# Attention heads in pairs on two row tiles, wider score stores, and an earlier estimate of the mean

### What is the reference?

```python
y = conv1d(x, K) + b                                   # 64 x 252 x 128, 5 taps
h = relu((y - mean(y)) * (gamma * rsqrt(var(y) + 1e-5)) + beta)   # mean, var over batch and time
z = layernorm(h)
q, k, v = z @ Wq + bq, z @ Wk + bk, z @ Wv + bv        # 8 heads of 16
p = pos_emb @ Wp + bp                                  # 511 positions
bd = rel_shift((q + bias_v) @ p.T)[..., :252] * scale  # row t is shifted by t
attn = softmax((q + bias_u) @ k.T * scale + bd)
h = h + (attn @ v) @ Wo + bo
out = h + layernorm(h)
```

### What does the change do?

- Heads go in pairs: an even head's stack has rows 0 to 63, the odd one's 64 to 127, with 4 rows for each of the 16 dimensions instead of 6 (three parts and, in `p_stack`, the bias rows). Each buffer of `q_stack` and `k_stack` now holds two heads.
- Halves of heads are taken in the order (even, first), (odd, first), (even, second), (odd, second). The position matmuls of a step stand between the two score matmuls instead of behind the transpositions, and read the other head's rows.
- Position scores are copied and stored 272 columns wide instead of 267.
- A skewed load goes out behind the first store of the next half instead of the second; key and query stacks go out behind other stores than before, the queries sooner.
- Chunk 0 is loaded ahead of the own frames; the mean is estimated before the frames are transposed; chunk 0's lags follow the first convolved pair. ScalarE's first copy of a convolution result waits for three bias loads (`vec_loaded`) and no longer for all 15 small weights.
- Residual, projection and moments of the first two quarters come before the last steps of attention.

```diff
@@ -16,11 +16,11 @@
 
 QUERY_SLOTS = (HIGH, HIGH, LOW)
 KEY_SLOTS = (HIGH, LOW, HIGH)
-STACK = 96
+STACK = 64
 
 
 BIAS_ROW = 3
-STEP = 6
+STEP = 4
 QUERIES, KEYS = 0, 1
 Q_SLOTS, K_SLOTS = 3, 2
 
@@ -62,10 +62,12 @@
         self.GROUPS = self.TP // self.WIN
         self.WROWS = self.WIN * self.B
         self.WCOLS = self.T + self.WIN - 1
+        self.STORED = 272
         self.PITCH = 288
         self.CHUNK = 4
         assert self.D == PARTS and self.H * self.DK == self.D and self.T == 252 and self.B == 8 and self.ALL == 64
-        assert self.WROWS == PARTS and self.SHIFT >= 0 and (self.WROWS - 1) * self.PITCH + self.WCOLS <= self.group_step()
+        assert self.WROWS == PARTS and self.SHIFT >= 0 and self.WCOLS <= self.STORED
+        assert (self.WROWS - 1) * self.PITCH + self.STORED <= self.group_step()
 
     def group_step(self):
         return self.WROWS * self.PITCH - self.WIN
@@ -89,10 +91,10 @@
         bv_rows = sb("bv_rows", [PARTS, s.D])
         bo_rows = sb("bo_rows", [PARTS, s.D])
         biases = sb("biases", [PARTS, 7])
-        p_stack = sb("p_stack", [STACK, s.H, s.PW], F32R)
-
-        q_stack = sb("q_stack", [STACK, Q_SLOTS, s.TP, s.B], F32R)
-        k_stack = sb("k_stack", [STACK, K_SLOTS, s.B, s.TP], F32R)
+        p_stack = sb("p_stack", [PARTS, s.H // 2, s.PW], F32R)
+
+        q_stack = sb("q_stack", [PARTS, Q_SLOTS, s.TP, s.B], F32R)
+        k_stack = sb("k_stack", [PARTS, K_SLOTS, s.B, s.TP], F32R)
         with ExitStack() as early:
             stats_block(nc, s, early, x_rest, x_own, tok_w, tok_b, tok_gamma, tok_beta, pos_emb, wq, bq, wk, bk, wv, bv, wp,
                         bp, bias_u, bias_v, wo, bo, w_qkv, w_heads, biases, wo_sb, bv_rows, bo_rows, ident, eps, y, norm, p_stack, q_stack, k_stack)
...
@@ -248,18 +258,18 @@
               .then_inc(raw_loaded[i % SLOTS], 16)
 
         sp.dma_start(w_in[:, :], tok_w).then_inc(w_loaded, 16)
+        load_chunk(0)
         for part in range(2):
             b = s.B // 2 * part
             sp.dma_start(x_in[:, s.B * part:s.B * (part + 1), :],
                          dram(x_own, b * s.S * s.D, [[s.D, PARTS], [PARTS * s.D, s.B], [1, s.D]]))\
               .then_inc(own_loaded[part], 16)
             if part == 0:
-                load_chunk(0)
+                for i, v in enumerate((tok_b, tok_gamma, tok_beta)):
+                    sp.dma_start(vec[:, i:i + 1], v.rearrange("(p a) -> p a", a=1)).then_inc(vec_loaded, 16)
         sp.dma_start(edge_in[:, :, :].rearrange("p t c -> p (t c)"),
                      dram(x_rest, (s.S - HALO) * s.D, [[s.S * s.D, s.OTHERS], [1, 2 * HALO * s.D]])).then_inc(edges_loaded, 16)
         load_chunk(1)
-        for i, v in enumerate((tok_b, tok_gamma, tok_beta)):
-            sp.dma_start(vec[:, i:i + 1], v.rearrange("(p a) -> p a", a=1)).then_inc(weights_loaded, 16)
         for dst, w in ((w_qkv[:, 0, :], wq), (w_qkv[:, 1, :], wk), (w_qkv[:, 2, :], wv), (wp_sb[:, :], wp),
                        (wo_sb[:, :], wo)):
             sp.dma_start(dst, w).then_inc(weights_loaded, 16)
...
@@ -391,13 +402,14 @@
             last.then_inc(edge_ready, 1)
 
         pe.wait_ge(w_copied, 2)
+        estimate_mean()
         transpose_x(0)
         for n in range(s.PAIRS):
             if n + 1 < s.PAIRS:
                 transpose_x(n + 1)
             convolve(n)
             if n == 0:
-                estimate_mean()
+                add_lags(0, range(SIZES[0]))
 
         pe.wait_ge(pos_loaded, 64)
         pe.wait_ge(x_low_cut, s.PAIRS)
@@ -407,7 +419,6 @@
                                     start=True, stop=True, is_transpose=True)
         last.then_inc(pos_transposed, 1)
         turn_edges()
-        add_lags(0, range(SIZES[0]))
         pe.wait_ge(weights_turned, 3)
         pe.wait_ge(pos_copied, 1)
         nc.tensor.matmul(y_p[1][:, 0:s.P], wp_heads[:, :], pos_t[:, 0:s.P], start=True, stop=True).then_inc(pos_projected, 1)
@@ -458,7 +469,7 @@
         def copy_y(n):
             act.wait_ge(y_ready, n + 1)
             if n == 0:
-                act.wait_ge(weights_loaded, 16 * 15)
+                act.wait_ge(vec_loaded, 16 * 3)
             nc.scalar.activation(y[:, s.NT * n:s.NT * (n + 1)], y_p[n % 2][:, 0:s.NT], ACT.Identity, bias=vec[:, 0:1])\
               .then_inc(y_copied, 1)
 
@@ -479,22 +490,22 @@
         nc.scalar.activation(w_t[:, 4, :], y_p[1][:, 0:PARTS], ACT.Copy).then_inc(w_copied, 1)
         act.wait_ge(w_copied, 2)
         nc.scalar.activation(w_parts[:, HIGH, :, :], w_t[:, :, :], ACT.Copy).then_inc(w_cut, 1)
-        copy_x(0)
-        copy_x(1)
-        copy_y(0)
         act.wait_ge(m_ready, 1)
         part = 1.0 / (PARTS * SIZES[0])
         nc.scalar.activation(m_rows[:, :], gram_p[0][:, 0:s.D], ACT.Copy, scale=part).then_inc(m_copied, 1)
         nc.scalar.activation(totals[:, 1:2], gram_p[0][:, s.D:s.D + 1], ACT.Copy, scale=part).then_inc(m_copied, 1)
+        copy_x(0)
+        copy_x(1)
+        high_part(0)
+        copy_y(0)
+        high_part(1)
         for n in range(2, s.PAIRS):
             copy_x(n)
             copy_y(n - 1)
-        high_part(0)
         copy_y(s.PAIRS - 1)
         act.wait_ge(pos_transposed, 1)
         nc.scalar.activation(pos_t[:, 0:s.P], x_tp[1][:, 0:s.P], ACT.Copy).then_inc(pos_copied, 1)
         copy_edges()
-        high_part(1)
         act.wait_ge(pos_projected, 1)
         nc.scalar.activation(pos_f[:, s.SHIFT:s.PW], y_p[1][:, 0:s.PW - s.SHIFT], ACT.Identity, bias=biases[:, 2:3])\
           .then_inc(pos_biased, 1)
@@ -547,23 +558,26 @@
             nc.vector.tensor_tensor(x_t[:, n % 2, LOW, :], x_tp[n % 2][:, :], x_t[:, n % 2, HIGH, :].bitcast(F32),
                                     ALU.subtract).then_inc(x_low_cut, 1)
 
+        dve.wait_ge(raw_loaded[0], 16)
+        sum_steps(0, first_sum[:, :], first_summed)
         dve.wait_ge(w_cut, 1)
         nc.vector.tensor_tensor(w_parts[:, LOW, :, :], w_t[:, :, :], w_parts[:, HIGH, :, :].bitcast(F32), ALU.subtract)\
           .then_inc(w_cut, 1)
         cut_x(0)
-        dve.wait_ge(raw_loaded[0], 16)
-        sum_steps(0, first_sum[:, :], first_summed)
-        for n in range(1, s.PAIRS):
-            cut_x(n)
+        cut_x(1)
+        low_part(0)
+        sum_steps(0, sums[:, 0, :], summed)
         dve.wait_ge(edges_loaded, 16)
         dve.wait_ge(m_copied, 1)
         nc.vector.tensor_tensor(edge_in[:, :, :], edge_in[:, :, :],
                                 m_rows[0:s.OTHERS, :].unsqueeze(1).to_broadcast([s.OTHERS, 2 * HALO, s.D]), ALU.subtract)\
           .then_inc(edges_centred, 1)
-        low_part(0)
-        sum_steps(0, sums[:, 0, :], summed)
+        for n in range(2, s.PAIRS):
+            cut_x(n)
+        low_part(1)
         nc.vector.memset(pos_f[:, 0:s.SHIFT], 0.0).then_inc(pos_padded, 1)
-        dve.wait_ge(weights_loaded, 16 * 15)
+        dve.wait_ge(vec_loaded, 16 * 3)
+        dve.wait_ge(weights_loaded, 16 * 12)
 
         nc.vector.tensor_scalar(biases[:, 5:6], biases[:, 0:1], biases[:, 3:4], s.SCALE, ALU.add, ALU.mult)\
           .then_inc(bias_step, 1)
@@ -576,7 +590,6 @@
           .then_inc(bias_step, 1)
         dve.wait_ge(bias_step, 4)
         nc.vector.tensor_scalar(by_head[:, :], by_head[:, :], biases[:, 6:7], None, ALU.mult).then_inc(by_head_ready, 1)
-        low_part(1)
         sum_steps(1, sums[:, 1, :], summed)
 
         dve.wait_ge(edge_ready, 1)
...
@@ -850,7 +864,7 @@
     ALL_GROUPS = s.H * s.GROUPS
     RAW_SLOTS = 6
     RAW_BANKS = 3
-    BUFFERS = 2
+    BUFFERS = 4
     E_SLOTS = 3
     QUARTERS = 4
     LAST = QUARTERS - 1
@@ -858,13 +872,16 @@
     DVE_COPIES = N - s.B
     EW = s.TP
     VALUES_AFTER = range(8, FIRST, 4)
-    RESIDUAL_BESIDE = (N - s.B, N - s.B + 3, N - s.B + 5)
+    RESIDUAL_BESIDE = (N - 10, N - 8, N - 6)
+    LAST_ADDED = (N // 2 - 5, N // 2 - 4, N // 2 - 1, N // 2)
+    MOMENTS_BESIDE = (N - 3, N - 1)
+    PROJECT_BESIDE = (N - 5, N - 3, N + 3)
     KEYS_OF = (PARTS, s.T - PARTS)
     OUT_ROWS = (((0, s.TT),), ((0, 112), (112, s.T - s.TT)))
     with ExitStack() as ctx:
         sb, ps, sem = opener(nc, ctx)
-        raw_sb = sb("raw_sb", [s.WROWS, RAW_SLOTS, s.CHUNK, s.WCOLS])
-        bd = sb("bd", [s.TT, BUFFERS, 2, s.B, s.T])
+        raw_sb = sb("raw_sb", [s.WROWS, RAW_SLOTS, s.CHUNK, s.STORED])
+        bd = sb("bd", [s.TT, BUFFERS, s.B, s.T])
         x_neg = sb("x_neg", [s.TT, 2, 2, s.T])
         neg_max = sb("neg_max", [s.TT, 2, 2])
         e_sb = sb("e_sb", [s.TT, E_SLOTS, 2, EW])
@@ -890,7 +907,7 @@
         raw_by_dve = sem("raw_by_dve")
         raw_stored = [sem(f"raw_stored{i}") for i in range(RAW_SLOTS)]
 
-        bd_loaded = [[sem(f"bd_loaded{i}_{f}") for f in range(QUARTERS)] for i in range(BUFFERS)]
+        bd_loaded = [[sem(f"bd_loaded{i}_{f}") for f in range(2)] for i in range(BUFFERS)]
         v_projected = sem("v_projected")
         v_copied = sem("v_copied")
         s_ready = sem("s_ready")
@@ -916,10 +933,14 @@
```

(140 more changed lines are left out.)

### Where does the old version spend its time?

One profiled execution on the slowest core, in us unless ns is written; L12 is line 12 of the kernel. 1 busy time (PEld: TensorE's weight loads), 2 busy tenths in 40 slices (PEclk: granted clock), 3 DMA queues, 4 the chain that ended last, 5 costly groups with the idle time before them and its releaser, 6 DMA issues.

```text
span 368.0 us, 5586 instructions; the slowest of 8 cores (356.3 to 368.0 us)
## 1 busy us (share of the span) xinstructions
PE 314.5 (85%) x1763; PEld 256.8 (70%) x1763; DVE 227.1 (62%) x581; ACT 162.3 (44%) x463; POOL 131.8 (36%) x92
## 2 busy tenths in 40 slices
PE   1939899899999996597574999989989999999970
PEld 1727688688888885455453888768878888888760
DVE  0304997996994004667533677737777777785453
ACT  3122417303030002686262766637767777654523
POOL 0019368116990000415032444424434444454300
PEclk9987999999999998569965999969999999999995
DMA  7830252055011000005999699995999899970004
GB/s 193 264 51 5 67 196 95 0 178 180 0 43 45 4 0 3 1 0 166 252 238 292 201 246 258 269 257 154 227 288 271 250 283 255 269 229 2 0 3 112
DMA packets 44619, 53.77 MB, mean 146 GB/s; under 512 B 4247, under 2 KB 42486, under 8 KB 43182
## 3 DMA queue, kind: packets, MB, share of 16 engines
q1 hardware_dynamic: 44590, 53.41, 53.7%
HBM read 27.76 MB, written 18.53 MB: 126 GB/s over the span
## 4 chain that ended last, share of the span: by engine, by line
PE 32%; DMA 13%; SPq 3%; DVE 2%; ACT 2%; issue 1%; ACTq 0%; DVEq 0%
PE o_p L1093 14%; PE s_p L1051 8%; DMA q_stack<-parts 6%; PE e_p L1075 6%; DMA scratch_scores<-raw_sb 4%; PE raw_p L1041 3%; DMA bd<-scratch_scores 3%; SPq L977 1%; SPq L117 1%; PE raw_p L1105 1%; ACT raw_sb L1147 1%; ACT h_sb L1181 1%; DVE stats L1228 1%; PE raw_p L1112 1%; DVE y L1223 0%
## 5 line engine op out<-in xcount | busy, mean ns | idle before, releaser
L1029 POOL TENSOR_TENSOR e_sb<-e_sb,inverse 128x504 f32<-128x504 f32 x64 | 65.7, 1027 | 107.8 <-DVE inverse L1197 107.8
L364 PE MATMUL gram_p<-x_parts 128*128 128x512 f32 x336 | 83.6, 357 | 2.8 <-DVE x_parts L541 2.8
L364 PEld LDWEIGHTS gram_p<-x_parts 128*128 128x128 f32 x336 | 62.7, 188 | 12.9 <-DVE x_parts L541 3.9
L1154 ACT ACTIVATE e_sb<-x_neg,neg_max 128x252 f32<-128x252 f32 x128 | 63.4, 501 | 17.9 <-DVE neg_max L1207 16.1
L1093 PE MATMUL o_p<-e_t,v_sb 128*32 128x128 f32 x512 | 70.4, 283 | 1.0 <-DVE y L1223 1.0
L1093 PEld LDWEIGHTS o_p<-e_t,v_sb 128*32 128x32 f32 x512 | 52.2, 112 | 11.5 <-issue 4.5
L1207 DVE CUSTOM_DVE_ANT_0 x_neg<-s_p,bd 128x252 f32<-128x252 f32 x128 | 48.3, 415 | 18.1 <-DMA bd<-scratch_scores 12.5
L305 POOL TENSOR_TENSOR x_raw<-x_raw,m_rows 128x3200 f32<-128x3200 f32 (+2 forms) x6 | 39.7, 6626 | 54.5 <-DMA x_raw<-in_x_rest 29.4
L1147 ACT ACTIVATE raw_sb<-raw_p 128x267 f32<-128x267 f32 x112 | 38.1, 391 | 46.2 <-PE raw_p L1041 46.1
L1051 PE MATMUL s_p<-k_stack,q_stack 96*128 96x256 f32 x128 | 48.6, 464 | 3.1 <-DMA k_stack<-parts 2.8
L947 DVE COPY e_t<-e_p 128x512 f32<-128x512 f32 x56 | 38.5, 687 | 15.8 <-PE o_p L1093 14.6
(11 more groups left out here) (172 smaller groups left out, 302.4 us busy)
## 6 DMA issues: line engine op xcount, KB each, us to landing
scratch_scores<-raw_sb SPq DMA_DIRECT2D x32, 534.0 KB, 7.6
bd<-scratch_scores SPq DMA_DIRECT2D x32, 504.0 KB, 7.5
x_raw<-in_x_rest SPq DMA_DIRECT2D x4, 1600.0 KB, 7.8
q_stack<-parts SPq DMA_DIRECT2D x24, 128.0 KB, 6.0
k_stack<-parts SPq DMA_DIRECT2D x24, 128.0 KB, 5.8
x_raw<-in_x_rest SPq DMA_DIRECT2D x1, 1536.0 KB, 15.0
x_in<-in_x_own SPq DMA_DIRECT2D x2, 512.0 KB, 10.7
x_raw<-in_x_rest SPq DMA_DIRECT2D x1, 768.0 KB, 8.9
```

What stands on the lines that cost most here:

```text
L364: nc.tensor.matmul(gram_p[bank][:, 0:2 * lags * s.D], high, data[:, t + lag:t + lag + lags, :, :].rearrange("p t a c -> p (t a c)"), start ...
L1029: nc.gpsimd.tensor_tensor(data, data, inverse[:, n % E_SLOTS, :].unsqueeze(2).to_broadcast([s.TT, 2, s.T]), ALU.mult).then_inc(normed, 1)
L1154: nc.scalar.activation(e_sb[:, n % E_SLOTS, a, 0:s.T], x_neg[:, n % 2, a, :], ACT.Exp, scale=-1.0, bias=neg_max[:, n % 2, a:a + 1], accum_ ...
```

### What were the times without the change?

| | before |
|---|---|
| measured, median of 3 | 366.43 us (366.35 to 368.84) |
| the profiled execution's own time | 369.9 us |
| its span on the slowest core (3) | 368.0 us |
| cores 0 to 3; 4 to 7 (median span) | 364.2; 358.9 us |
| busy PE, DVE, ACT, POOL | 314.5, 227.1, 162.3, 131.8 us |

### What did the forecast say?

TensorE was taken to bound the start, and TensorE and transfers, nearly balanced, attention. 366.4 - 6.3 (start) + 1.5 (later convolution) - 10.1 (query waits) - 3 (low clock) + 1 (wider stores) - 1.3 (end) = 348 us, range 338 to 360.

### What happened to the run time?

The kernel now needs 4.4% less time.

The changed kernel takes 351.43 us (median of 4 runs, 350.34 to 352.42), against 367.63 us for the kernel before beside it: a ratio of 0.9559, interval 0.9502 to 0.9616, or 16 us less. The profiled execution took 350.34 us, its slowest core 348.6 us (368.0 before); the cores now lie between 343.8 and 348.6 us, where they were spread from 356.3 to 368.0.

What follows compares the result with a forecast made beforehand.

Steps and rivals of the forecast that it cites:

- The wide store: Position-score stores in attention: 1.9% wider stores were to cost about 1 us.
- query waits: Attention: TensorE's waits for query stacks, 10.1 us in sum, all taken off through sooner loads and six heads of buffer.
- the low clock: Attention: 3 us taken off for work done at the low clock, 0.80 between 190 and 215 us.
- the end: End of attention: one or two moment groups and their aggregates move before the last steps, 1.3 us taken off.
- row tiles: Attention steps: running positions and scores in different rows may hide 0.25 us in some 50 steps, 12 us; almost none counted.
- The start: Moments' stage: waiting for three bias loads only frees 6.3 us of TensorE idling; a later first convolution gives back 1.5.
- The transfers: Smooth stretches of attention: shares of 1.07 and 1.06 already, so a faster TensorE would meet later skewed loads.
- The rival named for the slow side: Attention: crowded queue, late skewed loads, clock drops, row tiles serialising weight loads; about 372 us; chance 0.06 slower by over 1%.

### Why was the prediction right in its time, and wrong in one large step and some smaller ones?

The forecast was 348 us (338 to 360); 351.4 us was measured. That the two lie so close is in part luck, since two errors nearly cancelled. The wide store was charged 1 us and gave 7. Against that, 14.4 us were taken off for query waits, the low clock and the end; once the early start and the wide store are counted, only 3 to 4 us are left for these and the row tiles together.

**Main cause of the measured gain.** Two parts carry about 13 of the 16 us. Put alone into the kernel before, the earlier start of the moments' stage made it 1.6% faster (5.8 us), and storing 272 columns instead of 267 made it 1.9% faster (7 us). If the two multiply, 3 to 4 us are left to the rest together; the intervals of the three ratios make this remainder uncertain by about its own size. That does not make the rest free to drop: with the position matmuls put back behind the transpositions the changed kernel was 2.3% slower than the kernel before, and with the query loads put back by one half of a head it lost 6 us.

**The start: right.** The prediction took off 6.3 us that TensorE idled because ScalarE stood behind the last small weight, and gave 1.5 us back for a later first convolution. Alone, in the kernel before, the early start gave 5.8 us instead of these 4.8. The first convolution did begin 2.4 us later (13.58 against 11.16 us), but chunk 0's lags run from 19.85 us on instead of from 39.54, and normalisation begins over 6 us sooner.

**The query waits: right in kind, put down to one cause where there were two.** All 10.1 us on the slowest core were taken off for earlier loads. After the change 0.9 us or less is left on every core. With the query loads of the changed kernel moved back by one half a single wait of 10.2 us returned on the slowest core and the time rose by 1.7%. But widening the store alone, with the loads where they were, had already left 0.5 us or less of the waits after the first on every core (4.8 to 7.2 us in all, against 5.3 to 10.3): the later waits (2.4 of the 10.1 us) came from slow transfers, not from the place of their loads. So part of the 10.1 us was the wide store's.

**The transfers: the step that failed most.** The prediction read a share of 1.07 at 261 GB/s (the share of time in which the 16 transfer engines are busy) as a queue that is full by bytes, and so charged the wider store 1 us for 1.9% more bytes. Transfers did hold the kernel before back, but not by bytes: with the store alone 272 columns wide TensorE's gaps between 215 and 290 us were gone and the kernel took 7 us less. In the changed kernel the transfers moved up to 296 GB/s with a share of about 1, and with the rows stored 267 wide again and nothing else changed, 251 to 269; that cost 8 us for fewer bytes. Worked out from the profile's share and span of the slowest core, the same 44,590 packets took the 16 engines 186.5 us wide (53.5% of 348.6) and 196.8 us narrow (54.8% of 359.2). The share says how long the engines are occupied, not how much more they could move with rows of another form. What it is about rows of 1,088 instead of 1,068 bytes that matters (272 columns are a whole number of 64-byte pieces, 267 are not) was not separated.

The Trainium skill's page "DMA: Bandwidth & Descriptors", in "How a descriptor splits into AXI transactions", splits a descriptor (one contiguous piece of a transfer, here a row) that starts on a 256-byte boundary into transactions of 256 bytes and one for what is left over, counted in beats of 32 bytes. As an estimate by that count a row of either length needs 34 beats when it starts on such a boundary (four times 8, and 2 for the 44 or 64 bytes left over), so that the width would change nothing. The 1.9% measured here differs from that, and the measurement decides.

**Row tiles: counted as nothing, worth 0.11 us a step, and costly in the wrong place.** The prediction saw 0.25 us a step, 12 us in all, that might be hidden, and expected full transfers to eat it. The step fell from 2.37 to 2.26 us, since the position matmuls, one between the two score matmuls and one behind them, vanish into the scores (0.25 us) but the transpositions take 0.15 us longer behind 64-row matmuls. Where there are no position matmuls to hide, in the last 12 of the 64 steps, the row tiles only cost. Such a step took 334.25 - 332.13 = 2.12 us in the kernel before:

```profile
332.13 0.99 PE o_p L1093 x8
333.13 0.69 PE s_p L1051 x2
333.81 0.44 PE e_p L1075 x4
334.25 0.99 PE o_p L1093 x8
```

It takes 309.04 - 306.77 = 2.27 us in the changed one:

```profile
306.77 0.99 PE o_p L1127 x8
307.76 0.69 PE s_p L1082 x2
308.45 0.59 PE e_p L1109 x4
309.04 0.99 PE o_p L1127 x8
```

As an estimate from these steps, 52 times 0.11 us less 12 times 0.15 us leaves 4 us for the row tiles. The transfers carried the faster step only because the rows were wide: with them stored narrow, TensorE idled 1.3 to 2.4 us in 25. The rival named for the slow side, that row tiles make TensorE slower, was half true: with the position matmuls behind the transpositions a step took 2.70 us on 64 rows, where the same order took 2.37 us on 96. There TensorE goes from full-height matmuls to 64 rows and back twice a step, and pays 0.15 us more in the transpositions and 0.20 in the position matmuls; beside the scores it goes over once and pays only the 0.15.

The Trainium skill's page "TensorEngine Tiling (Array Packing)", in "Key Properties", says that changing the tiling mode drains TensorE. The step of 2.70 us against 2.26 us for the same matmuls agrees with it, though no run here shows the draining itself.

**The low clock: wrong.** 3 us were taken off because work at the low clock, 0.80 between 190 and 215 us, would go with the waits. That stretch did rise to 0.99, but an earlier one fell: from 166 to 190 us the changed kernel ran at 0.50, the lower of the two levels (1.2 GHz), where the kernel before had 0.86 (slowest cores), although TensorE was busy 21.63 of the 24 us there. Worked out from busy time and clock in stretches of 2 us from 130 us on, TensorE did about 34 us of its work at the lower level (median of the cores) instead of about 26; as an estimate, with work at half speed, that costs 4 us where 3 were to be won. The runs narrow the cause. In the kernel before, and in it with the early start alone or the wide store alone, the cores had 0.67 to 0.86 between 166 and 190 us; in the changed kernel and every variant of it they had 0.50 to 0.60, also with its position matmuls, store width, query loads or skewed loads put back. So neither the early start nor the wide store brings it; which of the other parts does, the row tiles, the order of the halves or another, was not tested.

**The end: right, a little large.** 1.3 us were taken off for moments before the last steps. From the last values matmul to the end of the span it is 12.6 us now against 13.6; no run separated this part.

**Skewed loads one store sooner** stood in the change and in no term of the sum, rightly: with these loads put one store later again, the ratio to the kernel before was 0.9551 against 0.9559.

### What carries over to other kernels?

- When transfers are at a share near 1, look at the form of their rows before their bytes: here 2% more bytes, in rows of 1,088 instead of 1,068 bytes, made the kernel before 1.9% faster, and TensorE's gaps in the smooth stretches went away with it.
- Smaller row tiles pay only where tiles of the same height stand side by side in the program. Count how often a step changes between heights: here, in the one other place that was tried, two 64-row matmuls alone between full-height ones made the step 2.70 us instead of 2.26, more than the 0.25 us that hiding them saves.
- A wait on one semaphore shared by many small loads holds up everything behind it on that engine; three loads with a semaphore of their own, together with the earlier mean, gave 5.8 us.

### What did the runs show of the hardware that was not expected?

- Five more columns in a stored row raised the rate of all transfers beside it: 251 to 269 GB/s with the changed kernel's rows stored narrow, 284 to 296 as it is, at shares of 0.95 to 1.01 in both.
- 64-row matmuls between full-height ones took TensorE 0.33 us more a step than 96-row ones in the same place (2.70 against 2.37 us).
- TensorE ran 24 us at a granted clock of 0.50 while it was busy 0.9 of the time (166 to 190 us of the changed kernel); just before it had worked at 0.86 (150 to 160 us) and then stood idle for 2.2 us. The idle time alone does not explain it: the kernel before stood idle for 2.0 us in the same place and then had 1.00 from 168 to 175 us.
